# Layout of the token list's values and of the query/key scratch, the place of the table copy, and the queue of the row stores

## The chip, the cores and the metric

The kernel runs on one core of a Trainium2 chip. The metric is the device time of one execution in microseconds (us). Engines are named as the profile names them: PE (TensorE), DVE (VectorE), ACT (ScalarE), POOL (GpSimd), SP (SyncE).

## The reference

The input is 32 images of 128 channels and 110 x 110 pixels in float32. Each image is normalised over its channels. A 7 x 7 convolution with dilation 5 over all channels gives one map; its sigmoid of gelu is the importance of each pixel. The 768 most important pixels of an image become tokens: scaled by the importance, with a position added, they go through one attention layer of 8 heads, two layer norms and a small feed-forward part, and their rows replace those of the image. All rows then pass a mixture of experts, in which each of 64 experts takes its 8 best rows of an image, and the result is added.

```
flat = imp[:, 0].reshape(B, -1)
_, idx = jax.lax.top_k(flat, K)          # K = 768 pixels per image
idx = jnp.sort(idx, axis=1)
tokens = jnp.take_along_axis(xf, idx[:, :, None], axis=1)
tokens = tokens + make_pos(H * H, C)[idx]
...
scores = jnp.einsum('bhqd,bhkd->bhqk', q, k_) * (1.0 / np.sqrt(hd)).astype(x.dtype)
attn = jax.nn.softmax(scores, axis=-1)
...
xf = xf.at[jnp.arange(B)[:, None], idx].set(t2)
```

## The kernel before, in words

Four phases follow one another: the token phase (`token_phase`, some 8,400 us of the span), the pick phase, the expert phase and the finish phase. Only the token phase is touched.

The token phase is a software pipeline over the 32 images. Round n holds up to five images at once: image n (`kn`) is read and turned into pixel rows, image n-1 (`kd`) gets its importances and the search for the 768th value, image n-2 (`kl`) gets its list of tokens, its gather and its projections, image n-3 (`ka`) its attention and feed-forward part, image n-4 (`kp`) is only waited for. Rounds 4 to 31 are a hardware loop; those before and behind it are written out.

Every engine walks the same round in three parts.

**Max part**, 48 steps: PE multiplies queries and keys (L1064), DVE reduces each result to its maxima (L870). Between them PE runs the convolution of image n-1 (L969), POOL scales the maps (L414, L430), ACT spreads rows of image n-1 (L503).

**Exp part**, 48 steps n = 0 to 47: PE computes scores (L1094), ACT takes their exp (L551), PE multiplies by the values (L1038, `weigh`, at odd n). PE's order is written by hand: at n = 3, 8, 13, ... 43 (`SEARCH_AT`) it sums the counts of one step of the search (`totals`, L978), and at n = 17, 22, 27, 32 (`LIST_AT`) it runs parts of `the_list` (L997), matmuls of one-hot rows with the list values `RH`. DVE goes through the nine search steps in its own order: `compare(i)` (L704 to L707), then for image n-2 `list_steps` (L748 to L752) at i = 0, `list_values` (L755 to L758) at i = 1, three `one_hots` (L767) at each i from 2 to 5, `read_list` at i = 6, then `narrow(i)` (L713 to L715), which waits for PE's totals. `one_hots` has two buffers, so the third of a step waits for PE's first matmuls of that step's `the_list`. Ahead of i = 3 and i = 6 stand `heads_out` 0 and 1 (L840, L841), behind the loop 2 and 3. When `read_list` has ended (L790), POOL issues twelve indirect gathers (L441, L444) and six indirect scatters (L450).

The list values stand in `RH`, a bf16 view of 30 columns of `PG`, 110 pixels of a partition apart by 452 bytes; `bone` says which of six blocks of 128 a pixel's place lies in. Before, both are walked block by block, with the pixel h as the innermost index.

**Dense part**, 28 groups of four pixel rows: PE waits for x load g (L350, ring of five buffers `XR`), turns it and multiplies it (L957, L958); ACT copies the results out (L486, L488) and spreads the last 42 rows of image n-1, DVE takes statistics (L647). Between the groups lie the projections and feed-forward parts. At group 8 DVE splits queries and keys into three bf16 parts (`split`, L824 to L826); POOL stores them to the scratch tensor `parts` (L458, two transfers) and loads them back by head into `QS` and `KS` (L463, twelve transfers, each into 16 partitions).

**The queues.** SP issues, in this order in a round: x loads 0 to 4; `copy_rows` (L362), a 6 MB copy of image n-2's rows from `current` to `table` in DRAM; `store_rows` 0 of image n-1 (L316); five gate stores (L369); `store_rows` 1; then x loads 5 to 27, each waiting for the group five before it; then two small stores (L391, L395). ACT issues `store_rows` 2, 3 and 4 ahead of its groups 1, 8 and 15 (`STORE_AT`). ACT's dense part waits for the gate stores before group 0 (L557), and for row store b of the image before it overwrites those rows of `XT` (L485).

```
STORE_AT = {1: 2, 8: 3, 15: 4}
...
if kl is not None:
    copy_rows(kl, ka)
if kd is not None:
    store_rows(sp, "sp_held", kd, 0)
    for b in range(5):
        store_gate(kd, b)
    store_rows(sp, "sp_held", kd, 1)
for g in range(XRING, GROUPS):
    if kn is not None:
        load(kn, g)
```

## Time and profile before

| what | value |
|---|---|
| median of three runs | 10719.09 us (10704.6 to 10722.5) |
| the profiled execution | 10740.92 us, span 10739.3 us |
| granted share of the TensorE clock over the span | 0.724 |
| busy: PE, PE weight loads, DVE, ACT, POOL | 7265.1, 4659.8, 6357.3, 4959.9, 2144.2 us |
| DMA queues of SP, of POOL and of ACT: share of 16 engines' span | 28.9%, 8.8%, 8.6% |

The span is the profiled execution from its first to its last instruction, and busy times are sums over it. PE's clock is granted by a throttle, at full or at half speed, and 0.724 is its mean. A view by stretches gives busy time, clock and DMA share of each stretch; the timeline lists instructions in order of time and says in brackets how long an engine sat idle before one and who ended that.

### The profile page before, as it was taken

How to read it: one execution, taken by the hardware profiler on the slowest of the kernel's cores; microseconds unless marked ns; L12 is line 12 of the kernel's file. 1: busy time of each engine (PE TensorE's matmuls, PEld its weight loads, DVE VectorE, ACT ScalarE, POOL GpSimd, SP SyncE). 2: the span in 40 equal slices, each digit the busy share in tenths (PEclk: the TensorE clock that was granted, in tenths of full speed). 3: DMA queues.
4: the chain of work that ended last, by engine and by line, in shares of the span. 5: the costliest groups of instructions: out<-in, count | busy, mean ns of one | idle time of the engine just before them, and what ended most of it. 6: DMA issues, size and time to landing. Idle time of an engine off the chain costs nothing. (4 is left out here: it accounts for less than half of the span.)

```text
span 10739.3 us, 151677 instructions
## 1 busy us (share of the span) xinstructions
PE 7265.1 (68%) x44262; PEld 4659.8 (43%) x44262; DVE 6357.3 (59%) x14744; ACT 4959.9 (46%) x9025; POOL 2144.2 (20%) x2069
## 2 busy tenths in 40 slices
PE   4677776667667766676667667776677545767766
PEld 4344444344434443333434344443342334666665
DVE  5666666666666666666666666666666586233332
ACT  5454444444444444444444444444452685133333
POOL 1211121111122111221111111122111121222221
PEclk7777777777777777777777777777776776677775
DMA  5343444444444333344443333333332455478888
GB/s 156 103 110 103 109 109 106 107 108 105 109 113 110 101 101 101 102 107 106 106 105 101 101 101 101 101 103 103 102 101 68 157 194 171 155 304 315 314 309 308
DMA packets 1243730, 1472.34 MB, mean 137 GB/s; under 512 B 483228, under 2 KB 1044639, under 8 KB 1238711
## 3 DMA queue, kind: packets, MB, share of 16 engines
q1 hardware_dynamic: 874518, 938.57, 28.9%
q0 software_dynamic: 77360, 205.50, 8.8%
q10 hardware_dynamic: 291056, 318.54, 8.6%
q8 instruction: 393, 6.44, 0.3%
q14 instruction: 403, 3.29, 0.1%
HBM read 872.39 MB, written 793.38 MB: 155 GB/s over the span
## 5 line engine op out<-in xcount | busy, mean ns | idle before, releaser
L551 ACT ACTIVATE pmem<-pair 128x768 f32<-128x768 f32 x1536 | 1208.0, 808 | 1762.1 <-PE pair L1094 1164.8
L870 DVE TENSOR_REDUCE mx<-pair 128x1 f32<-128x768 f32 x1536 | 1421.0, 953 | 493.5 <-PE pair L1064 379.2
L503 ACT ACTIVATE XT<-XT,Bn,A 110x128 f32<-110x128 f32 x3520 | 1496.4, 488 | 121.9 <-issue 83.4
L1064 PE MATMUL pair<-kmem,qmem 96*128 96x384 bf16 x3072 | 1071.7, 446 | 590.6 <-DVE mx L870 381.2
L957 PE MATMUL bank<-K,XR 128*110 128x128 f32 x3520 | 1048.0, 298 | 368.9 <-DMA XR<-in_x 342.2
L1094 PE MATMUL pair<-qmem,kmem 99*128 99x384 bf16 x3072 | 949.0, 421 | 514.6 <-ACT pmem L551 304.3
L958 PE MATMUL bank<-WGc,XR 128*110 128x113 f32 x7040 | 1224.2, 278 | 0.0
L647 DVE BATCH_NORM_STATS2 ST<-XT 110x6 f32<-110x128 f32 x3520 | 744.1, 279 | 688.3 <-ACT XT L486 647.8
L958 PEld LDWEIGHTS bank<-WGc,XR 128*110 128x110 f32 x7040 | 1131.2, 196 | 16.8 <-issue 16.8
L486 ACT ACTIVATE XT<-bank 110x512 f32<-110x512 f32 (+1 forms) x896 | 528.5, 590 | 1031.5 <-PE bank L958 1015.8
L1672 ACT ACTIVATE OT<-bank 128x440 f32<-128x440 f32 x704 | 508.0, 768 | 1001.9 <-PE bank L1784 711.9
L1784 PE MATMUL bank<-K,FT 110*128 110x110 f32 x3520 | 608.3, 339 | 449.5 <-DMA FT<-table 238.5
L1038 PE MATMUL bank<-pmem,V 128*32 128x384 f32 x6144 | 892.0, 664 | 3.9 <-ACT pmem L551 3.9
L1064 PEld LDWEIGHTS pair<-kmem,qmem 96*128 96x128 bf16 x3072 | 258.1, 112 | 1238.5 <-DVE mx L870 997.7
L1094 PEld LDWEIGHTS pair<-qmem,kmem 99*128 99x128 bf16 x3072 | 266.6, 120 | 1194.7 <-ACT pmem L551 795.0
L1595 DVE COPY OT<-bank 128x440 f32<-128x440 f32 x352 | 330.4, 939 | 757.9 <-PE bank L1784 541.0
L1784 PEld LDWEIGHTS bank<-K,FT 110*128 110x128 f32 x3520 | 499.4, 190 | 555.4 <-issue 292.1
L957 PEld LDWEIGHTS bank<-K,XR 128*110 128x110 f32 x3520 | 510.9, 145 | 456.2 <-issue 408.8
L441 POOL DMA_INDIRECT X1n<-current,curi x192 | 206.2, 1074 | 2430.9 <-DVE gstep L790 2097.8
L969 PE MATMUL bank<-PG,K 110*110 110x105 f32 (+3 forms) x3136 | 657.2, 360 | 12.8 <-POOL PG L414 12.8
L414 POOL TENSOR_TENSOR PG<-PG,moments 110x770 f32<-110x770 f32 x224 | 340.9, 1551 | 1577.1 <-DVE moments L679 1577.1
L969 PEld LDWEIGHTS bank<-PG,K 110*110 110x110 f32 x3136 | 582.2, 206 | 59.3 <-issue 30.0
(278 smaller groups left out, 11603.1 us busy)
## 6 DMA issues: line engine op xcount, KB each, us to landing
table<-current SPq DMA_DIRECT2D x32, 6050.0 KB, 22.3
FT<-table SPq DMA_DIRECT2D x352, 550.0 KB
out<-OT ACTq DMA_DIRECT2D x352, 550.0 KB
XR<-in_x SPq DMA_DIRECT2D x864, 220.0 KB, 3.5
current<-XT ACTq DMA_DIRECT2D x96, 1210.0 KB
GR<-glog SPq DMA_DIRECT2D x384, 256.0 KB, 6.6
glog<-PG SPq DMA_DIRECT2D x160, 605.0 KB
current<-XT SPq DMA_DIRECT2D x64, 1210.0 KB
```

Source lines behind the costliest of these rows:

```text
L486: a_.activation(XT[:, 4 * g:4 * g + n, :], PD[g % 2][0:H, 0:n * C].rearrange("p (a c) -> p a c", a=n), ACT.Copy).then_inc(S["xt_copied"], 1)
L503: ins = a_.activation(XT[:, h, :], XT[:, h, :], ACT.Identity, bias=Bn[:, h:h + 1], scale=A1[:, h:h + 1])
L551: a_.activation(PR[n % 4][:, :, :], halves(PS[n % 2]), ACT.Exp).then_inc(S["exp_done"], 1)
L647: step(v.bn_stats(ST[:, h, :], XT[:, h, :]))
L870: v.tensor_reduce(mx[:, n:n + 1], halves(PS[n % 2]), AX.XY, ALU.max).then_inc(S["max_read"], 1)
L957: t.transpose(PD[g % 2][0:H, j * C:(j + 1) * C], xs, ident)
L958: ins = t.matmul(PO[g % 2][0:H, j * MAPS:(j + 1) * MAPS], xs, WGc[:, :], start=True, stop=True)
L969: ins = t.matmul(PO[0][0:H, lo:hi], K[0:H, C_SH + DIL * j:C_SH + DIL * j + H], PG[:, lo + d:hi + d, i * TAPS + j], start=(n == 0), stop=(n ...
L1038: ins = t.matmul(PD[g % 2][32 * j:32 * j + 32, 0:HALF], V[:, kc, 4 * (g // 2) + j, :], PR[(2 * m + j // 2) % 4][:, j % 2, :], start=(kc == ...
L1064: ins = t.matmul(PS[n % 2][:, a, 0:HALF], QS[0:KROWS, h, q * 128:(q + 1) * 128], KS[0:KROWS, h, a * HALF:(a + 1) * HALF], start=True, stop ...
L1094: ins = t.matmul(PS[n % 2][:, a, 0:HALF], KS[:, h, kc * 128:(kc + 1) * 128], QS[:, h, (g % 2) * HALF:(g % 2 + 1) * HALF], start=True, stop ...
L1784: ins = t.transpose(ps[part][:, j * H:(j + 1) * H], FT[n % RING][:, a + j, :], K[0:H, C_ID:C_ID + H])
```

## The change

Six edits, all in the token phase.

- `RH`, `bone` and the operations of `list_values` are walked pixel by pixel, with the block as the innermost index; the values and their places stay. The subtraction of `list_steps` reads `steps` transposed.
- PE runs `the_list` two blocks at a time at n = 14, 16, 19, 21, 24 and 26. DVE builds four one-hots at each of i = 2, 3, 4, and `read_list` stands at i = 5. `heads_out` 0, 1, 2 stand behind the list work of i = 3, 6, 8.
- SP waits for the last `max_parts` of image n-3, which DVE signals at the start of the exp part, before it issues `copy_rows`. The row and gate stores stay behind it.
- Row stores 2, 3, 4 go to SP, ahead of x loads 6, 13 and 20.
- The scratch tensor is laid out part by part, in the order that the loads read, so each load reads one contiguous piece of DRAM; the stores become six transfers instead of two.

```diff
-        RH = RHf.rearrange("p h (j b) -> p j b h", b=6)
+        RH = RHf.rearrange("p h (j b) -> p h j b", b=6)
...
-        bone = moments[:, :, :].rearrange("p a h -> p (a h)").bitcast(BF16).rearrange("p (b h) -> p b h", b=6)
+        bone = moments[:, :, :].rearrange("p a h -> p (a h)").bitcast(BF16).rearrange("p (h b) -> p h b", b=6)
...
-        LIST_AT = {17: (0, 3), 22: (3, 6), 27: (6, 9), 32: (9, NA)}
+        LIST_AT = {14: (0, 2), 16: (2, 4), 19: (4, 6), 21: (6, 8), 24: (8, 10), 26: (10, NA)}
...
                 if kl is not None:
+                    if ka is not None:
+                        sp.wait_ge(S["max_parts"], at(ka, 4, 4))
                     copy_rows(kl, ka)
...
                 for g in range(XRING, GROUPS):
+                    if kd is not None and g - XRING in STORE_AT:
+                        store_rows(sp, "sp_held", kd, STORE_AT[g - XRING])
                     if kn is not None:
                         load(kn, g)
...
-                        pool.dma_start(scr["parts"][n, :, :, :], parts).then_inc(S[f"parts_out{n}"], 16)
+                        for part in range(3):
+                            pool.dma_start(scr["parts"][n, part, :, :, :].rearrange("d h n -> h d n"), parts[:, part, :]
+                                           ).then_inc(S[f"parts_out{n}"], 16)
...
-                            pool.dma_start(dst[g * HD:(g + 1) * HD, :, :],
-                                           scr["parts"][n, :, part, :].rearrange("(h d) n -> d h n", d=HD)
+                            pool.dma_start(dst[g * HD:(g + 1) * HD, :, :], scr["parts"][n, part, :, :, :]
...
                 for g in range(GROUPS):
-                    if kd is not None and g in STORE_AT:
-                        store_rows(act, "act_held", kd, STORE_AT[g])
...
-                    step(v.tensor_tensor(bone[:, :, :], steps[:, 0:6, :], steps[:, 1:7, :], ALU.subtract))
+                    step(v.tensor_tensor(bone, steps[:, 0:6, :].rearrange("p m h -> p h m"),
+                                         steps[:, 1:7, :].rearrange("p m h -> p h m"), ALU.subtract))
...
-                    step(v.tensor_scalar(RH[:, 0, :, :], bone[:, :, :], K[0:H, C_W:C_W + 1], None, ALU.mult))
-                    step(v.tensor_tensor(RH[:, 1, :, :], bone[:, :, :], bc(K[0:H, C_HROW:C_HROW + H], [H, 6, H], 1), ALU.mult))
+                    step(v.tensor_scalar(RH[:, :, 0, :], bone, K[0:H, C_W:C_W + 1], None, ALU.mult))
+                    step(v.tensor_tensor(RH[:, :, 1, :], bone, bc(K[0:H, C_HROW:C_HROW + H], [H, H, 6], 2), ALU.mult))
                     for j in range(3):
-                        step(v.tensor_tensor(RH[:, 2 + j, :, :], bone[:, :, :], bc(sp3[:, j, :], [H, 6, H], 1), ALU.mult))
+                        step(v.tensor_tensor(RH[:, :, 2 + j, :], bone, bc(sp3[:, j, :], [H, H, 6], 2), ALU.mult))
...
-                    if ka is not None and i in (3, 6):
-                        heads_out(i // 3 - 1)
                     if kd is not None:
                         compare(i)
...
-                        if 2 <= i < 6:
-                            one_hots(3 * (i - 2), min(3 * (i - 2) + 3, NA))
-                        if i == 6:
+                        if 2 <= i < 5:
+                            one_hots(4 * (i - 2), min(4 * (i - 2) + 4, NA))
+                        if i == 5:
                             read_list()
+                    if ka is not None and i in (3, 6, 8):
+                        heads_out((3, 6, 8).index(i))
                     if kd is not None:
                         narrow(i)
                 if ka is not None:
-                    heads_out(2)
                     heads_out(3)
...
-        "parts": nc.dram_tensor("parts", (2, C, 3, KTOK), BF16, kind="Internal").ap(),
+        "parts": nc.dram_tensor("parts", (2, 3, HD, NH, KTOK), BF16, kind="Internal").ap(),
```

## Rows read from the trace of the kernel before

**Rows 1.** Timeline of SP's queue: start us, us, engine, line, operation, count.

```profile
3988.34 0.61 SPq L362 DMA_DIRECT2D table<-current  x1
...
4043.73 0.36 SPq L316 DMA_DIRECT2D current<-XT  x1
4044.69 22.32 SPq L369 DMA_DIRECT2D glog<-PG  x5
...
4247.61 0.61 SPq L362 DMA_DIRECT2D table<-current  x1
```

**Rows 2.** Stretches, one round's exp and dense parts: length, busy by engine, clock, DMA share, GB/s.

```profile
4053.00:4158.00 105.00, 67.38 (x431) 23.23 (x431) 52.75 (x104) 48.05 (x80) 18.04 (x18) 0.68 0.20 49
4158.00:4244.00 86.00, 65.16 (x453) 56.38 (x451) 60.86 (x237) 51.16 (x110) 7.49 (x14) 0.84 0.64 153
```

**Rows 3.** Timeline of DVE, exp part of that round.

```profile
4064.39 1.81 DVE L755 TENSOR_SCALAR PG<-moments,K 110x660 bf16<-110x660 bf16 x1
...
4068.92 9.69 DVE L758 TENSOR_TENSOR PG<-moments,sp 110x660 bf16<-110x660 bf16 x3
```

**Rows 4.** Timeline of PE, the totals of search steps 2, 3 and 4.

```profile
4081.71 0.53 PE L978 MATMUL bank<-cnt,K 110*110 110x7 f32 x2 [12.15 <-DVE cnt L707]
...
4094.96 0.54 PE L978 MATMUL bank<-cnt,K 110*110 110x7 f32 x2 [2.84 <-DVE cnt L707]
...
4105.23 0.53 PE L978 MATMUL bank<-cnt,K 110*110 110x7 f32 x2 [1.63 <-DVE cnt L707]
```

**Rows 5.** Groups by line and shape, whole span: busy us, mean ns of one.

```profile
L705 DVE TENSOR_TENSOR cmpb<-imp,ths 110x770 bf16<-110x770 f32 x256 | 253.1, 989 | 8.8
...
L751 DVE TENSOR_REDUCE t<-ST 110x110 f32<-110x550 bf16 x32 | 37.0, 1157 | 0.0
...
L750 DVE TENSOR_TENSOR moments<-ST 110x660 bf16<-110x660 bf16 x32 | 18.4, 574 | 1.1
```

**Rows 6.** Stretches within the exp part: as rows 2.

```profile
4088.00:4121.00 33.00, 26.84 (x184) 11.51 (x187) 16.69 (x36) 15.12 (x26) 0.00 (x0) 0.64 0.00 1
...
4139.00:4158.00 19.00, 7.82 (x34) 1.56 (x35) 1.06 (x5) 5.89 (x10) 7.75 (x8) 0.50 0.08 21
```

**Rows 7.** Timeline of POOL: first gather and last scatter of that round.

```profile
4125.95 1.76 POOL L441 DMA_INDIRECT X1n<-current,curi  x1 [74.93 <-DVE gstep L790]
...
4148.20 0.97 POOL L450 DMA_INDIRECT glog<-negt,rowi  x1 [0.31 <-issue]
```

**Rows 8.** Timeline of PE at the end of the exp part.

```profile
4141.83 0.82 PE L1094 MATMUL pair<-qmem,kmem 99*128 99x384 bf16 x2 [6.23 <-issue]
4147.49 0.82 PE L1094 MATMUL pair<-qmem,kmem 99*128 99x384 bf16 x2 [4.84 <-ACT pmem L551]
```

**Rows 9.** The page's DMA issues: count, KB each, median us to landing.

```profile
table<-current SPq DMA_DIRECT2D x32, 6050.0 KB, 22.3
...
XR<-in_x SPq DMA_DIRECT2D x864, 220.0 KB, 3.5
```

**Rows 10.** Stretch with row stores 0, 1 and the gate stores: as rows 2.

```profile
4044.00:4079.00 35.00, 21.48 (x93) 4.55 (x91) 32.94 (x37) 20.03 (x39) 7.02 (x3) 0.65 0.67 161
```

**Rows 11.** Timeline of ACT, dense part: the copies of groups 16 and 17.

```profile
4211.49 0.58 ACT L486 ACTIVATE XT<-bank 110x512 f32<-110x512 f32 x1
4223.85 0.60 ACT L486 ACTIVATE XT<-bank 110x512 f32<-110x512 f32 x1 [11.34 <-PE bank L958]
```

**Rows 12.** Line 463, dense part: duration ns min/median/max, first and last start; landing.

```profile
L463 POOL DMA_DIRECT2D qmem<-parts x6: 530/532/566, 4199.4 to 4202.0; - x6
L463 POOL DMA_DIRECT2D kmem<-parts x6: 530/532/532, 4202.5 to 4205.1; - x6
...
DMA to landing us min/median/max: 4.0/9.4/16.4
```

**Rows 13.** Line 350, the x loads issued from 4204 to 4213: as rows 12.

```profile
L350 SPq DMA_DIRECT2D XR<-in_x x5: 332/333/333, 4204.5 to 4210.3; - x5
...
DMA to landing us min/median/max: 15.2/15.6/16.1
```

More of the change, by code:

```diff
@@ L457, in one @@
                         hold(pool, outer["pool_held"])
-                        pool.dma_start(scr["parts"][n, :, :, :], parts).then_inc(S[f"parts_out{n}"], 16)
+                        for part in range(3):
+                            pool.dma_start(scr["parts"][n, part, :, :, :].rearrange("d h n -> h d n"), parts[:, part, :]
+                                           ).then_inc(S[f"parts_out{n}"], 16)
                     for n, (dst, order) in enumerate(((QS, (0, 0, 1, 1, 0, 2)), (KS, (0, 1, 0, 1, 2, 0)))):
-                        pool.wait_ge(S[f"parts_out{n}"], at(kl, 16, 16))
+                        pool.wait_ge(S[f"parts_out{n}"], at(kl, 48, 48))
                         hold(pool, outer["pool_held"])
                         for g, part in enumerate(order):
-                            pool.dma_start(dst[g * HD:(g + 1) * HD, :, :],
-                                           scr["parts"][n, :, part, :].rearrange("(h d) n -> d h n", d=HD)
+                            pool.dma_start(dst[g * HD:(g + 1) * HD, :, :], scr["parts"][n, part, :, :, :]
                                            ).then_inc(S["heads_in"], 16)
```

## The prediction

> **What bounds the kernel now.** I read the page first: PE is busy for 68% of the span and no other engine for more, so the time lies in waits. SP's queue gives the period: one table copy to the next is 259.3 us [rows 1], and 28 of the rounds are loop rounds of that kind. The view by stretches cuts a round: the exp part takes 105 us with PE busy for 67 and ACT for 48, the dense part 86 us [rows 2]; what is left, some 68 us, is the max part and the turn of the loop. The timelines of the exp part show where its idle time is. DVE's list values take from 4064.39 to 4078.61, 14.2 us [rows 3], and search step 2, queued behind them, keeps PE waiting 12.15 us; step 3 costs it another 2.84 us and step 4 1.63 us [rows 4]. In the last 20 us PE is busy for only 7.8 us in 19 [rows 6], with stops of 6.23 and 4.84 us [rows 8], while POOL issues gathers and scatters from 4125.95 to 4149.17 [rows 7]. In the dense part one stop stands out: PE delivers group 17 11.34 us late [rows 11], for x loads issued from 4204.5 to 4210.3 take 15.2 to 16.1 us [rows 13], against a median of 3.5 [rows 9]. They were issued among the head loads, which run from 4199.4 to 4205.1 + 16.4 = 4221.5 [rows 12].
>
> **List values by pixel.** What is slow today is writing one bf16 per pixel, 452 bytes apart: 3.23 us for 660 elements, 4.9 ns each [rows 3]. A write into consecutive places goes at 989 / 770 = 1.28 ns an element [rows 5], so a far place costs 3.6 ns more. Afterwards six elements lie side by side. Estimate for a product of two tensors: 660 x 1.28 ns, and 110 pixels x 1.5 far places x 3.6 ns, is 0.84 + 0.59 = 1.4 us; the tensor-by-scalar product takes 1.81 today, about half a tensor product, so 0.7. Sum 0.7 + 4 x 1.4 = 6.3 us, **a gain of 7.9**. Bounds: five at the consecutive bf16 rate of 0.57 us [rows 5] make 2.9 (gain 11.3); all as today, gain 0. I take the middle, as runs of six are neither. The Trainium skill (SBUF — State Buffer, Specifications and Door 1) has 16-byte lines of which each crossing costs; by it a run of 12 bytes that often straddles a line touches one or two, which speaks for the same 1.5 places, and the sum would stay.
>
> The subtraction now reads with the pixel as the outer index. The reduction of L751 reads that way at 1157 / 550 = 2.1 ns an element, the subtraction today takes 0.57 us [rows 5]; 660 x 2.1 ns is 1.4 us, **a loss of 0.9** (bounds 0 and 2.3, if both inputs cost). All of it lies in the chain that ends PE's wait of 12.15 us, which is longer than the net gain of 7.0; so it counts in full.
>
> **The list's new places.** PE's waits at steps 3 and 4 come from DVE's third one-hot, which waited for PE's list matmuls four slots later. Now these stand one slot behind the totals, and a fourth one-hot takes the place of the third. PE waits less for counts, but can wait some tenths for a one-hot. Of 4.5 us I take back **a gain of 2.5** (bounds +4.5 and, if four one-hots and `heads_out` outrun PE's five slots, -3). `read_list` stands one search step earlier and the chain in front of it is shorter, so the gathers begin some 25 us earlier. They are then in the middle of the exp part and not at its end. PE hardly advances while they run; I take that stop to move with them: **0** (bounds -6 and +6).
>
> **PE's clock.** The stretch 4088 to 4121 ran at 0.64 of full clock with PE busy for 26.8 us [rows 6]; at full clock that is 17.2, a gain of at most 9.6 us. In 4139 to 4158 it stood at 0.50, behind PE's idleness [rows 6]. With the long wait gone I expect some of it to be granted, and to lose a part behind the gathers: **a gain of 3** (bounds 9.6 and -3, five pairs of steps behind the gathers at half clock). What is late next on this chain is ACT's exp, of which the part has 48 us of work [rows 2].
>
> **The table copy.** It takes 22.3 us [rows 9]. Taken out of the turn of the loop, it leaves the engines' first instructions there alone: **a gain of 1** (bounds 0 and 3; no row shows what it cost). Behind it on SP are row store 0, five gate stores, row store 1: these began at 4043.73 and kept the DMA engines at 0.67 until 4079 [rows 1, 10]. They will begin at about 4057 + 22 and end at about 4114. ACT waits for the gate stores ahead of group 0, now at 4158, later at about 4146: 32 us of cover. If it went, the end of the stores would be the start of the dense part, us for us. The next to wait for the copy is the copy of the next round: free. **0.**
>
> **Row stores on SP.** ACT loses three issues between its groups, off the chain: nothing. The seven stores of SP in 35 us are 5 us each by their equal number of pieces (22 x 110), and 1.24 MB at 161 GB/s is 7.7 us by bytes [rows 10]. x loads 6, 13 and 20 stand behind it in one queue and have four groups' time: 5.8 us at the pace of 4204.5 to 4210.3 [rows 13], 86/28 x 4 = 12.3 at the mean [rows 2]. Store 2 starts a slow stretch with slack, store 3 should be through before the head loads, store 4 will be caught by them and lies in front of load 20. SP's own issues took 22.32 / 5 = 4.5 us where one store stood before another [rows 1]; that is the bound for an issue. **A loss of 1.5** (bounds 0 and 13, below).
>
> **The scratch.** Four more issues on POOL at some 0.53 us each [rows 12] make the head loads begin about 1 us later, and the stop of group 17 ends that much later: **a loss of 1** (bounds 6 and a gain of 11.3, if the head loads became short). Twelve loads of 192 KB in 22.1 us are 107 GB/s [rows 12]. This is what speaks against the layout edit: each load writes 16 partitions before and after. 
>
> **The sum.** -7.9 + 0.9 - 2.5 + 0 - 3 - 1 + 0 + 1.5 + 1 = -11.0 us a round. Rounds with list and attention are 31, fully occupied ones 29: 30 x 11.0 = 330 us. The profiled execution took 10740.9 us, so 10411; it stands 21.8 us above the median of the three runs, so **10389 us**.
>
> **Rivals.**
> - *The exp part gives back what it gets* (0.17). The gathers meet the search's remaining steps, at which DVE and PE wait for each other, and the clock stays at half. For it: the 19 us at 0.50 [rows 6]. Against: at the end of the part they stop everything already. Gain 7.0 + 1 - 2.5 with a loss of 4: 1.5 us a round, 10675.
> - *Head loads become short* (0.07). 11 us more: 22 a round, 10060. For it: contiguous 12 KB pieces. Against: 107 GB/s is a rate that the number of partitions explains.
> - *List values stay slow* (0.07): the write side costs per element, not per far place. -11.0 + 7.9 = -3.1 a round, 10626.
> - *Slower: x loads behind the row stores* (0.11). Place: loads 13 to 16 in SP's queue. If store 3 delays them into the head loads, which start at 4199.4 [rows 12], PE stops at group 13 instead of 17, four groups of 5.8 / 4 us earlier, 5.8 us, and after them waits for store 4, 7.7 us, ahead of load 20: 13.5 us a round. It decides where the dense part loses more than the rest gains, 7.0 + 1 - 1 = 7 us if pacing and clock bring nothing: then +6.5 a round, 10914. For it: loads in the head loads' time are late by 12 us at once. Against: store 3 is under way ahead of group 16 today as well, and that group has no wait in front [rows 11].
> - *That the change does not do what it says* gets nothing of its own: stores, copy and list are moved by the order of the code; what could fail is the price of a far place, the third rival.
>
> **How the numbers follow.** My forecast, 6 to 17 us a round, has 0.58: 10209 to 10539. A measurement of this kernel can tell about 0.2% from no change, 21 us, under 1 us a round. The range takes in the forecast and the rivals at 10626 and 10675 in part: 10190 to 10670. The short head loads and the slower case stay outside, with part of the first rival. Faster 0.82: forecast, short head loads, slow list values and most of the first rival. Same 0.05. Slower 0.13.
>
> **What would show it.** Right: L755 at about 0.7 us and L758 at 1.4 each; PE's wait at step 2 near 5 us; gathers about 25 us earlier in the round; an exp part of 90 to 95 us; the head loads still about 22 us with the stop at one group; the gate stores ended over 20 us before group 0. Wrong: a dense part of over 92 us, an idle wait for x loads at groups 6, 13 or 20, ACT's group 0 waiting for a DMA, or PE's stops with the gathers adding up to much more or less than today.

## The result

The changed kernel takes 9973.19 us (median of 8 runs, 9931.03 to 9998.53) against 10721.96 us of the kernel before beside it (8 runs, 10704.6 to 10732.23): ratio 0.9298, 95% interval 0.928 to 0.9316. That is 749 us less. The forecast was 10389 us, 330 us less, with a range of 10190 to 10670: the direction was right, the gain is over twice what was forecast and the time lies below the range.

### The profile page after: what moved, and what is told of

The parts are those of the page before. It is cut to its first block and busy times, and to the rows that moved or that the text cites. A ratio compares the mean times of both kernels' runs of the same rounds, so it can differ in the third digit from the quotient of the medians.

```text
span 9982.1 us, 151831 instructions
## 1 busy us (share of the span) xinstructions
PE 7124.9 (71%) x44262; PEld 4622.1 (46%) x44262; DVE 6042.0 (61%) x14744; ACT 4959.9 (50%) x9025; POOL 2227.5 (22%) x2197
## 5 line engine op out<-in xcount | busy, mean ns | idle before, releaser
L961 PEld LDWEIGHTS bank<-WGc,XR 128*110 128x110 f32 x7040 | 1134.0, 196 | 11.9 <-issue 11.9
L1041 PE MATMUL bank<-pmem,V 128*32 128x384 f32 x6144 | 854.6, 637 | 17.9 <-ACT pmem L556 17.6
L434 POOL TENSOR_TENSOR PG<-PG,gsc 110x1408 f32<-110x1408 f32 x160 | 408.2, 2586 | 877.1 <-DVE gsc L699 877.1
```

The source lines that it names most:

```text
L961: ins = t.matmul(PO[g % 2][0:H, j * MAPS:(j + 1) * MAPS], xs, WGc[:, :], start=True, stop=True)
L1041: ins = t.matmul(PD[g % 2][32 * j:32 * j + 32, 0:HALF], V[:, kc, 4 * (g // 2) + j, :], PR[(2 * m + j // 2) % 4][:, j % 2, :], start=(kc == ...
```

## The profile after

The list values, in the timeline of DVE, first two search steps of one round (start us, us, engine, line, operation):

```profile
3255.51 1.42 DVE L753 TENSOR_TENSOR moments<-ST 110x660 bf16<-110x660 bf16 x1
...
3261.13 0.39 DVE L759 TENSOR_SCALAR PG<-moments,K 110x660 bf16<-110x660 bf16 x1
3261.43 0.84 DVE L760 TENSOR_TENSOR PG<-moments,K 110x660 bf16<-110x660 bf16 x1
3262.19 2.35 DVE L762 TENSOR_TENSOR PG<-moments,sp 110x660 bf16<-110x660 bf16 x3
```

L753 is the subtraction (L750 before), L759 to L762 are the list values (L755 to L758). A product now takes 0.84 us where it took 3.23 [rows 3], the five together 0.39 + 4 x 0.84 less overlap, 3.4 us for 14.2.

The totals in the timeline of PE, same round:

```profile
3254.66 0.53 PE L981 MATMUL bank<-cnt,K 110*110 110x7 f32 x2 [1.96 <-DVE cnt L710]
...
3267.64 0.36 PE L981 MATMUL bank<-cnt,K 110*110 110x7 f32 x2 [2.22 <-DVE cnt L710]
```

and PE's waits in an exp part (engine, line, releaser: us in total, times, longest), first before, in the one of [rows 4], then in this one:

```profile
PE bank L978 <- DVE cnt L707: 19.3, 5, 12.1
...
PE pair L1097 <- ACT pmem L556: 9.4, 4, 7.5
PE pair L1097 <- issue: 4.5, 3, 3.2
PE bank L981 <- DVE cnt L710: 4.2, 2, 2.2
```

The wait of 12.15 us [rows 4] is 2.22, and those of steps 3 and 4 are gone: 4.2 us of waits for counts where there were 19.3. What is left are stops of up to 7.5 us while POOL gathers and scatters (timeline of POOL, first and last of the 18), from 44 us into the exp part:

```profile
3293.25 1.77 POOL L445 DMA_INDIRECT X1n<-current,curi  x1 [46.28 <-DVE gstep L794]
...
3316.30 0.97 POOL L454 DMA_INDIRECT glog<-negt,rowi  x1 [0.31 <-issue]
```

The stretches answering to [rows 2]: this round's max, exp and dense part, then the exp parts of two other rounds, then 30 us within each of those two, from 20 us after its start (columns as there):

```profile
3191.00:3249.00 58.00, 48.20 (x197) 26.07 (x197) 47.97 (x63) 20.47 (x46) 24.86 (x14) 0.71 0.01 1
3249.00:3327.60 78.60, 59.47 (x429) 21.42 (x428) 42.77 (x104) 47.57 (x79) 18.82 (x18) 0.74 0.57 164
3327.60:3419.60 92.00, 62.69 (x457) 54.49 (x453) 63.87 (x250) 53.81 (x114) 9.77 (x18) 0.87 0.64 154
...
3714.00:3789.00 75.00, 57.14 (x428) 21.07 (x428) 42.69 (x103) 47.65 (x79) 18.59 (x18) 0.78 0.60 172
4170.50:4258.80 88.30, 68.50 (x429) 23.66 (x430) 42.87 (x103) 47.91 (x79) 17.66 (x18) 0.64 0.51 146
...
3734.00:3764.00 30.00, 29.11 (x283) 13.64 (x284) 23.70 (x64) 24.95 (x43) 7.25 (x7) 1.00 0.77 200
4190.50:4220.50 30.00, 30.00 (x215) 13.01 (x214) 18.90 (x50) 16.18 (x28) 1.91 (x2) 0.50 0.77 200
```

**This is the main thing to see.** The exp part has the same work in every round (428 or 429 PE instructions, ACT 48 us), yet takes 75.0 us in one round and 88.3 in another. In the first PE goes through 283 instructions in 30 us with the clock at full, in the second through 215 with the clock at half (1.2 GHz), and it is busy all 30 us. Before, every exp part took 104 to 105 us at 0.66 to 0.68. Now they lie between 74.8 and 88.7.

The two rounds already differ 11 us into the exp part, where the clock comes back from the half level at which the max part ends. In the short round it is still at half there, in the long one it is already full (columns as before):

```profile
3724.60:3726.10 1.50, 1.50 (x8) 0.43 (x4) 1.47 (x3) 0.94 (x3) 0.00 (x0) 0.50 0.77 259
4181.00:4182.50 1.50, 1.42 (x12) 0.27 (x10) 1.47 (x3) 1.50 (x4) 0.00 (x0) 1.00 0.66 226
```

It is so in all 23 rounds read below. Where the clock is full again 12.2 to 12.5 us into the exp part, PE waits 1.2 to 1.3 us for the second count and keeps the full clock to 50 us in 7 rounds of 8. Where it is full again at 9.1 to 10.7 us, PE waits 2.0 to 2.2 us there, and in all 15 rounds the clock falls to half at 19 to 21 us.

In the timeline of SP's queue the copy stands in the exp part, the five gate stores behind it take 38.09 us to issue (22.32 before, [rows 1]), and the twelve head loads still take 22 us (3373.0 to 3378.3 + 16.8 against [rows 12]).

```profile
3253.64 0.61 SPq L362 DMA_DIRECT2D table<-current  x1
3254.79 0.36 SPq L316 DMA_DIRECT2D current<-XT  x1
3255.74 38.09 SPq L369 DMA_DIRECT2D glog<-PG  x5
3294.36 3.66 SPq L316 DMA_DIRECT2D current<-XT  x1
```

The head loads (line view of the dense part, as [rows 12]):

```profile
L469 POOL DMA_DIRECT2D qmem<-parts x6: 487/487/522, 3373.0 to 3375.5; - x6
L469 POOL DMA_DIRECT2D kmem<-parts x6: 487/487/487, 3376.0 to 3378.3; - x6
...
DMA to landing us min/median/max: 4.9/12.7/16.8
```

**The balance of a round.** Cut at the first matmul of each part and averaged over 23 of the loop's rounds (the sums of the stretches' rows):

| us a round | all | max | exp | PE busy in exp | PE idle in exp | dense |
|---|---|---|---|---|---|---|
| before | 259.4 | 61.6 | 104.4 | 66.8 | 37.6 | 93.4 |
| after | 233.4 | 57.9 | 82.1 | 63.2 | 18.9 | 93.5 |
| forecast of the difference | -11.0 | -1 | -12.5 | -3 | -9.5 | +2.5 |
| measured | -26.0 | -3.7 | -22.3 | -3.6 | -18.7 | +0.1 |

## The experiments

The runs of one table below, where it says nothing else, had the same runs of the kernel before beside them. From table to table these took 10724 to 10737 us, so a difference of 10 us or so across tables says nothing.

### The two list edits, alone and together

**e1_values:** the kernel before with `RH` and `bone` by pixel (the diff's first, second and list-step edits). **e2_order:** with `LIST_AT`, four one-hots a step, `read_list` at 5 and the places of `heads_out`. **e3_both:** both. **e4_copy:** only the wait in front of `copy_rows`, so the copy starts in the exp part.

> The kernel before with the list values walked by pixel, and nothing else. Theory: the five operations fall from 14.2 to about 3.5 us and the subtraction rises by 0.9, all of it inside PE's wait at search step 2, so a round loses 9 to 11 us: 10380 to 10440 us. Rival (the clock): with that wait gone PE also keeps its full clock up to the gathers, 15 us or more a round: under 10260 us.

> The kernel before with only the new order of the list: PE's parts at 14 to 26, four one-hots a search step, the list read at step 5, heads_out moved. Theory: it removes PE's waits at steps 3 and 4 and the pace between them, 5 to 9 us a round: 10440 to 10570 us. Rival (the order only pays once the values are fast): under 2 us a round, 10660 to 10720 us.

> Both edits of the list together. Theory that the exp part's 26 us come from DVE's list work alone: 24 to 27 us a round less, 9900 to 9990 us, more than the sum of the two alone, because the clock rises only if no wait is left. Rival (additive, and the rest comes from the queues): the sum of the two alone, about 10150 us.

> The kernel before with only the table copy moved into the exp part. Theory: the max part falls from 61.6 to about 58 us, as in the changed kernel, since the loop's first instruction fetches no longer share the DMA engines with it: 10610 to 10640 us. Rival: the max part fell for another reason (what the round before left behind), no change, 10700 to 10740 us. Third: the stores behind the copy hold something up in the exp part, slower than 10740 us.

| kernel | us | ratio to before, 95% | mean max / exp / dense |
|---|---|---|---|
| e1_values | 10358.03 | 0.9651 (0.9635 to 0.9667) | 61.9 / 91.6 / 93.2 |
| e2_order | 10374.63 | 0.9661 (0.9645 to 0.9678) | 60.5 / 95.5 / 91.0 |
| e3_both | 9905.41 | 0.9219 (0.9184 to 0.9253) | 60.6 / 81.3 / 91.1 |
| e4_copy | 10645.75 | 0.9915 (0.9899 to 0.9932) | 58.0 / 104.4 / 93.5 |

The kernel before stood at 10737.06. The values give 379 us, a little more than theory. The order gives 362 us, 11.7 in each of 31 rounds where the prediction had 2.5 and my new theory up to 9.6: both too low. Together they give 832, more than 379 + 362 = 741. Both list edits alone are faster than the whole change. PE's waits for counts over the span, in the waits view of the kernel before:

```profile
PE bank L978 <- DVE cnt L707: 667.8, 168, 16.5
```

of e1_values:

```profile
PE bank L979 <- DVE cnt L707: 346.8, 168, 13.2
```

of e2_order:

```profile
PE bank L977 <- DVE cnt L707: 508.9, 78, 16.5
```

and of e3_both:

```profile
PE bank L978 <- DVE cnt L707: 196.8, 78, 13.2
```

The order alone takes away 90 of the 168 waits, three a round, and 159 us, 5.1 a round: all of what [rows 4] show at steps 3 and 4. Another 3.4 us a round are stops of PE in the exp part that end on nothing the profile shows, in the waits view of the kernel before:

```profile
PE pair L1094 <- issue: 197.3, 79, 7.7
```

and of e2_order:

```profile
PE pair L1093 <- issue: 90.9, 44, 7.0
```

The max part gives 1.1 and the dense part 2.4. In the dense part PE idles as long as before (28.3 us for 28.2) and is busy for 62.7 us instead of 65.3, so there it is the clock. Some 15 us into the dense part stand eight matmuls of the projections (L1008 before, L1007 in e2). The timeline of PE has them at 5.49 us in the kernel before:

```profile
4172.95 5.49 PE L1008 MATMUL pair<-TT,Wqkv 128*128 128x384 f32 x8 [2.89 <-DVEq L849]
```

and at 2.85 us in e2_order:

```profile
4970.30 2.85 PE L1007 MATMUL pair<-TT,Wqkv 128*128 128x384 f32 x8 [2.99 <-DVEq L849]
```

Over 23 rounds these eight take 5.4 us in the kernel before and 3.7 in e2_order, and the granted clock from 15 to 21 us into the dense part is 0.52 and 0.84. In the first 12 us it is 0.95 and 0.97: the clock does not enter the dense part low, it falls within it. A dense part of 90.3 to 91.4 us comes with every version below that has the list's new order and the old scratch layout (e9 aside, which moves the gathers to its start); the kernel before, e1 and e4, with the old order, have 93.2 to 93.5. That the reason is the gathers' earlier end, 14.3 us ahead of the dense part instead of 8.4, is argued and not shown.

The copy's 3 us a round has a row too, DVE's maxima in the groups by line over the span (busy us, mean ns, idle before and releasers). In the kernel before:

```profile
L870 DVE TENSOR_REDUCE mx<-pair 128x1 f32<-128x768 f32 x1536 | 1421.0, 953 | 493.5 <-PE pair L1064 379.2 <-issue 97.0
```

in e10_spread, which comes below and has the copy at the turn, as before:

```profile
L871 DVE TENSOR_REDUCE mx<-pair 128x1 f32<-128x768 f32 x1536 | 1418.8, 952 | 464.7 <-PE pair L1064 362.0 <-issue 84.2
```

and in e4_copy:

```profile
L872 DVE TENSOR_REDUCE mx<-pair 128x1 f32<-128x768 f32 x1536 | 1418.0, 952 | 399.6 <-PE pair L1066 381.6
```

In e4_copy a wait of some 3.2 us a round, ahead of the third maximum, is gone; it ended on nothing that the profile shows. What it is stays open: in e15_spread_dose, with the copy at the turn of the loop and four more instructions of DVE a round, it has gone as well (0.4 us in all).

### The copy and the stores beside both list edits; runs of two; no scatters

**e5_both_copy:** e3 with the copy's wait. **e6_stores:** e5 with the row stores on SP (all of the change but the scratch layout). **e7_runs2:** e3 with each product walked as `rearrange("p h (c k) -> p c h k", k=2)`, three blocks' pairs one after another, so that only two elements lie side by side. **e8_no_scatter:** e3 without the six scatters that mask the gate rows of the chosen pixels, so those rows keep their values.

> Both list edits and the table copy, with row stores and scratch as before. Theory: the copy's 91 us add to the 832 of the list: 9805 to 9840 us, which would be the fastest version and put the price of the two other queue edits at 130 to 160 us. Rival: the copy's gain is eaten in the exp part, now that this is 23 us shorter and the gate stores end close to its end: 9890 to 9950 us.

> As e5 with row stores 2, 3, 4 on the sync queue too; it is the changed kernel without the new scratch layout. Theory A, the row stores are what costs (x loads stand behind them): about 9930 to 9970, as the changed kernel. Theory B, the scratch layout costs (six small stores, head loads later): about 9820, as e5. Theory C, half each: 9890.

> e3 with the list values written in runs of two bf16 (one 4-byte word) instead of six: blocks 0 and 1 of every pixel, then 2 and 3, then 4 and 5. Theory (what is slow is a lone 2-byte write; whole words are free wherever they lie): 0.84 us an operation as in e3, and e3's time, 9905 us within 0.5%. Rival (every move to a far place costs 3.6 ns): 330 places add 1.2 us to each of four operations and 0.6 to the first, 5 us a round, 10060 us.

> e3 without the six scatters that mask the chosen pixels' gate rows, so the experts choose among rows that should be out. Theory (PE's stop in the exp part lasts as long as POOL issues indirect transfers): POOL's 23 us become 15, the stop of 14 to 16 us falls to 6 to 9, 6 to 8 us a round less: 9660 to 9730 us. Rival (the stop belongs to the gathers' landings or to something else of fixed length): 9880 to 9930 us.

| kernel | us | ratio to before, 95% |
|---|---|---|
| e5_both_copy | 9945.38 | 0.9274 (0.9258 to 0.9289) |
| e6_stores | 9931.04 | 0.9262 (0.9245 to 0.9278) |
| e7_runs2 | 9992.08 | 0.9334 (0.9297 to 0.937) |
| e8_no_scatter | 9762.29 | 0.9101 (0.9076 to 0.9126) |

e5 ends where its rival had it: the copy's gain is lost beside both list edits. The max part shortens by 2.7 us (60.6 to 57.9), and the exp part grows by 3.5 (81.3 to 84.8), PE's busy time there from 63.5 to 65.0. e6 met the number of its theory A (9930 to 9970) but not its reason: against e5 the row stores cost nothing. For e7 the time misleads, the rows don't (groups by line and shape, DVE):

```profile
L762 DVE TENSOR_TENSOR PG<-moments,sp 110x660 bf16<-110x660 bf16 x96 | 75.2, 843 | 0.0
...
L760 DVE TENSOR_TENSOR PG<-moments,K 110x660 bf16<-110x660 bf16 x32 | 27.0, 842 | 0.0
L759 DVE TENSOR_SCALAR PG<-moments,K 110x660 bf16<-110x660 bf16 x32 | 19.7, 617 | 0.0
```

With runs of two a product of two tensors takes 0.84 us as with runs of six; only the product by a scalar is longer, 0.62 for 0.39. So 0.2 us a round of DVE's work separates e7 from e3, and their times differ by 87 us (in the profiled executions, 9947.0 and 9918.9, by 28). There, too, the exp part's mix of long and short rounds sets the time. e8 gives 4.6 us a round for six of eighteen indirect transfers, between the two expectations: PE's idle time in the exp part falls from 17.8 to 11.9 us. So PE's stops go with these transfers, as the prediction assumed.

### Moving pieces of the list work

Four edits of e3_both. **e9_late_read:** `if i == 5` to `if i == 8` ahead of `read_list()`. **e10_spread:**

```diff
-        LIST_AT = {14: (0, 2), 16: (2, 4), 19: (4, 6), 21: (6, 8), 24: (8, 10), 26: (10, NA)}
+        LIST_AT = {19: (0, 2), 21: (2, 4), 24: (4, 6), 26: (6, 8), 29: (8, 10), 31: (10, NA)}
-                        if i == 0:
+                        if i == 1:
                             list_steps()
-                        if i == 1:
+                        if i == 2:
                             list_values()
-                        if 2 <= i < 5:
-                            one_hots(4 * (i - 2), min(4 * (i - 2) + 4, NA))
-                        if i == 5:
+                        if 3 <= i < 6:
+                            one_hots(4 * (i - 3), min(4 * (i - 3) + 4, NA))
+                        if i == 6:
                             read_list()
```

**e11_heads_old:** `heads_out(2)` behind the loop again. **e12_both_parts:** the scratch layout added.

> Both list edits, but the list is read off (and so POOL's twelve gathers and six scatters begin) at search step 8 instead of step 5, some 18 us later in the exp part; nothing else is moved. Against 9905 us with both list edits. Theory A (what the earlier place of POOL's indirect transfers gives is real: PE's stops for which the profile names no releaser fell from 197 us to 68 us in all): most of those 4 us a round come back, the gathers run into the end of the exp part as they did before the change, 10000 to 10060. Rival B (the stop only moves with the gathers, as the prediction had it, and the fall came from other things): 9880 to 9930.

> Both list edits, with the list's DVE work moved one search step later throughout: steps at i = 1, values at i = 2, one-hots at i = 3, 4, 5, read at i = 6, PE's list matmuls five slots later. It sets the list work apart from the first two search steps, where PE still waits about 2 us each for counts. Theory A (each us of DVE's chain ahead of a count is paid by PE, and an unbroken PE keeps its full clock between 20 and 50 us of the exp part): 9800 to 9880. Rival B (the same work waits elsewhere; the gathers are 7 us later; the clock goes down anyhow): 9890 to 9960.

> Both list edits, but the third heads_out stands behind the loop again, as before the change. Against 9905 us. Theory A (the order edit took 2.4 us off the dense part, 93.4 to 91.0, because DVE brings one heads_out less into it and so reaches the split, and POOL the head loads, some 2 us earlier): 9950 to 9990. Rival B (the dense part is shorter for another reason, the earlier token gathers above all): 9890 to 9920.

> Both list edits and the scratch layout alone, with the copy and the row stores as before. Against 9905 us. Theory A (the layout costs what the difference of the full change, 9973, to the same without it, 9931, says: the stores to the scratch land later and the head loads begin later): 9940 to 9975. Rival B (that difference came with the copy or the stores' queue): 9890 to 9920. A gain of over 100 us would mean that contiguous pieces make the head loads short, which the full change did not show.

| kernel | us (lowest to highest) | ratio to before, 95% | mean max / exp / dense |
|---|---|---|---|
| e9_late_read | 10025.42 (9993.26 to 10117.26) | 0.9365 (0.9308 to 0.9422) | 60.3 / 66.4 / 109.3 |
| e10_spread | 9819.3 (9815.31 to 9827.13) | 0.9161 (0.9146 to 0.9177) | 60.6 / 76.7 / 91.3 |
| e11_heads_old | 9978.14 (9940.7 to 10013.98) | 0.9318 (0.9293 to 0.9343) | 60.5 / 82.4 / 91.0 |
| e12_both_parts | 9922.9 (9912.53 to 9971.36) | 0.9255 (0.9239 to 0.927) | 60.3 / 82.6 / 91.2 |

With the gathers moved to the turn from exp to dense part (e9), the exp part loses 14.9 us and the dense part gains 18.2. Of the 14.9 us, 9.9 are idle time of PE and the rest busy time, at a clock of 0.80 for 0.70; of the 18.2 us, 14.6 are idle time. So the gathers carry their stop, some 10 to 15 us, with them wherever they stand. At the turn it shows in part as PE's wait for DVE's last `heads_out` (waits view of e9):

```profile
PE pair L1003 <- DVE U L842: 249.7, 31, 16.6
```

e10_spread is the run that settles most. It does the same work, its gathers begin at nearly the same place (43.4 us into the exp part for 45.5), and its exp part takes 76.5 to 77.0 us in every one of the 23 rounds. Two of them (stretches, as [rows 2]):

```profile
3388.10:3464.60 76.50, 56.28 (x429) 20.79 (x430) 42.70 (x103) 47.56 (x79) 17.35 (x18) 0.80 0.27 66
4759.60:4836.50 76.90, 56.62 (x429) 20.76 (x430) 42.66 (x103) 47.56 (x79) 17.35 (x18) 0.77 0.27 66
```

PE's second wait for counts is gone (142.5 us in 48 waits over the span, for 196.8 in 78), and PE has no stop of over 0.5 us from 6 to 49 us into the exp part. From 13 to 50 us the clock is full in all 23 rounds; one of them, PE alone (length, busy, clock, DMA share, GB/s):

```profile
3401.10:3438.10 37.00, 35.19 (x331) 1.00 0.25 63
```

e11 met its number but not its reason: the dense part stayed at 91.0. e12 lies between. Both are smaller than what the uneven clock does.

### Where the clock is even

Three edits of e10_spread. **e13_spread_copy:** the copy in the exp part. **e14_spread_copy_stores:** e13 with the row stores on SP. **e15_spread_dose:** `list_steps()` at i = 0 and again at i = 1, the same values twice.

> The list work one search step later (9819 us, exp part 76.7 us in every round, clock 0.77 to 0.80) with the table copy in the exp part. Theory A (the copy's 3 us a round were eaten only because the exp part of the other version goes over to half clock in some rounds; here it does not): 9725 to 9760. Rival B (the copy in the exp part slows something there, whatever the clock): 9800 to 9840, with an exp part of 79 us or more in every round. In between, 9770 to 9800, if the shifted start brings some rounds back to half clock.

> As the one before, with row stores 2, 3 and 4 issued by the sync engine among the x loads. Theory A (they cost nothing, as beside both list edits): within 20 us of the version without. Rival B (a cost was hidden by the changing clock): over 30 us more. A gain of over 20 us would mean that ACT's issues of them were on the path.

> The list work one search step later, with list_steps run twice, at i = 0 and again at i = 1: the same values, and 3.8 us more of DVE's time a round, standing in front of the second count, where both list edits have it. Theory A (a wait of some 2 us of PE at the second count, about 15 us into the exp part, decides whether the clock is granted from 20 to 50 us): a time well above its direct price, 9890 to 9990, and an exp part that changes from round to round between 75 and 89 us with clocks from 0.8 to 0.6. Rival B (only the wait itself is paid, at most 2 us a round, with the clock as in the version without): 9819 to 9880, exp part even from round to round.

Then, two edits of these: **e16_spread_full:** e14 with the scratch layout, so the whole change with the list one step later. **e17_spread_copy_heads:** e13 with `heads_out(2)` behind the loop.

> The whole change with the list work one search step later: the version with copy and row stores (9739 us, 0.9075 of the kernel before) with the scratch layout added, so that the layout's price is read where the clock is even from round to round. Theory A (the layout delays the head loads by some 2 us a round and the stop behind them with them, as 9973 against 9931 said): 9765 to 9800. Rival B (that difference was the changing clock's): within 15 us of 9739.

> The fastest version (list work one search step later, copy in the exp part, 9725 us) with the third heads_out behind the loop again. The same edit beside both list edits gave 9978 against 9905, but left the dense part at 91 us. Theory A (that 73 us was the changing clock: here the place of one heads_out, 0.6 us of DVE, is worth under 1 us a round): 9715 to 9750. Rival B (its place is worth 2 us a round by itself): 9775 to 9810.

| kernel | us (lowest to highest) | ratio to before, 95% | mean max / exp / dense |
|---|---|---|---|
| e13_spread_copy | 9725.01 (9717.71 to 9728.5) | 0.9061 (0.9046 to 0.9076) | 57.9 / 76.4 / 91.0 |
| e14_spread_copy_stores | 9739.31 (9733.75 to 9745.35) | 0.9075 (0.906 to 0.909) | 57.9 / 76.6 / 91.2 |
| e15_spread_dose | 9871.44 (9850.75 to 9876.18) | 0.919 (0.9174 to 0.9205) | 58.0 / 81.4 / 90.9 |
| e16_spread_full | 9786.26 (9763.09 to 9798.06) | 0.9111 (0.9096 to 0.9127) | 57.8 / 76.4 / 93.3 |
| e17_spread_copy_heads | 9730.39 (9725.15 to 9736.95) | 0.9065 (0.905 to 0.908) | 58.0 / 76.7 / 90.8 |

e13: the copy's whole gain is there, 94 us, 3.3 us a round. e14: the row stores cost 14 us, 0.5 a round, or less: all four of its runs lie above all four of e13, but the intervals of the ratios overlap. e16: the scratch layout costs 47 us, 1.5 a round, all in the dense part. PE's two waits there, for x loads and for DVE's `sel`, are 232.1 + 173.7 us in e14 and 110.4 + 342.9 in e16, 47.5 more; the head loads begin 44.9 us into it instead of 40.8, 4.1 us later where the prediction had about 1. The waits view of e14:

```profile
PE bank L959 <- DMA XR<-in_x: 232.1, 34, 21.1
...
PE pair L985 <- DVE sel L739: 173.7, 31, 14.0
```

and of e16:

```profile
PE pair L986 <- DVE sel L740: 342.9, 32, 14.0
...
PE bank L960 <- DMA XR<-in_x: 110.4, 48, 20.8
```

e17: the third `heads_out` has no price of its own, so e11's 73 us are left to the uneven clock. e15: the time is below what I expected if the clock went over in most rounds (9890 to 9990) and within what the rival allowed (9819 to 9880), but its second sign speaks for the clock. The exp part is uneven again, 79.0 to 86.5 us; a long and a short round, and 27 us within each, from 28 us after its start:

```profile
2723.30:2809.80 86.50, 66.14 (x429) 22.67 (x430) 46.49 (x107) 48.20 (x79) 17.91 (x18) 0.66 0.24 59
2959.50:3038.50 79.00, 57.37 (x428) 20.91 (x428) 46.24 (x107) 47.76 (x79) 17.39 (x18) 0.79 0.27 64
2751.00:2778.00 27.00, 27.00 (x191) 11.40 (x183) 17.56 (x50) 15.09 (x25) 1.28 (x2) 0.50 0.01 2
2987.00:3014.00 27.00, 25.35 (x245) 11.64 (x244) 20.21 (x57) 21.21 (x35) 6.65 (x7) 1.00 0.07 17
```

More than that, in none of the 23 rounds is the clock full from 13 to 50 us: its mean there is 0.70 in 5 rounds and 0.91 to 0.95 in 18, where e10 has 1.00 in all. The stretch answering to e10's, in the same two rounds:

```profile
2736.20:2773.20 37.00, 33.36 (x255) 0.70 0.24 59
2972.50:3009.50 37.00, 33.63 (x308) 0.95 0.25 63
```

The shortest rounds stand 2.3 us over e10's, which is the wait itself; the mean is 4.7 over. So about half of the dose's price in the exp part is the wait and half the clock. The max part, 2.6 us shorter for the DVE stop named above, hides some of it in the total.

## Why the prediction was wrong

**The bound and the places were right.** PE's wait at search step 2, for DVE's list values, was what to remove; the gathers moved 27.8 us earlier (45.0 us into the exp part for 72.8; forecast 25), the head loads stayed at 22 us with one stop, and nothing was late behind SP's queue. **The sizes failed**, term by term, in us a round:

| term | forecast | measured, and in what |
|---|---|---|
| list values | -7.9 | -10.8 (rows of DVE) |
| subtraction | +0.9 | +0.9 (0.57 to 1.42) |
| list's new places | -2.5 | -5.1 in waits for counts, -11.7 in all (e2) |
| gathers' stop | 0 | it moves with them (e9); PE's other idle time in the exp part fell by about 3.6 |
| PE's clock | -3 | -3.6 of busy time as a mean of uneven rounds; -10.4 where it stays full (e10) |
| table copy | -1 | -2.9 alone (e4), -3.3 in e13, lost beside e3 |
| row stores on SP | +1.5 | 0.5 or less (e14) |
| scratch | +1 | +1.5 (e16, medians); 2.1 by the dense parts of the profiled executions |

- *List values.* The step that failed is "six elements at 1.28 ns and 1.5 far places of 3.6 ns": the first half gives 660 x 1.28 = 0.84 us, which is to the digit what was measured, and the second is zero. The price of the old order was that of a bf16 which is written alone, not of a far jump: e7, with three times as many runs as e1, shows no price of a run at all for a product of two tensors. No run writes single elements close together, so whether a lone write costs less there stays open. By the Trainium skill (SBUF — State Buffer, Specifications) a 16-byte line needs at least two hits for full bandwidth, and each crossing to a new line pays a penalty. The trace agrees with the first half: 0.84 us with two elements side by side, 3.23 with one. It shows nothing of the second, on which the prediction leaned: 330 places (e7) cost as much as 110 (e1), and the measurement decides.
- *The list's places.* The step that failed is taking back 2.5 of 4.5 us for fear of waits for one-hots. All of 4.5 came, and the waits for counts fell from 19.3 us in an exp part to 4.2 where 7.0 + 2.5 = 9.5 less was forecast, 15.1 less measured: 2.9 from the values, 2.7 here.
- *Gathers' stop.* The stop itself moved, as assumed (e8, e9). What the term left out is the rest: 3.6 us of PE's other idle time in the exp part went with the list's new order (e2), and so did 2.4 us of the dense part, where the clock stays higher. The latter paid for the dense part's losses, which were forecast at +2.5: it came to +0.1.
- *Clock.* The mean was nearly right and by luck: I took one number for what is a choice between two courses of a round. Of 10.4 us to be had in PE's busy time (66.8 to 56.5 in e10) the change collects 3.6.
- *Copy.* The term was sized at 1 and is 2.9. The stop that goes with it is in a view of the profile before, 97.0 us at L870 of waits without a releaser. As the stop also goes in e15, with the copy in its old place, the copy is not shown to be its cause.

The sum: the exp part misses by 9.8 (2.9 values, 2.7 places, 3.6 stops, 0.6 clock), the max part by 2.7, the dense part by 2.4; 15 us a round, over some 29 full rounds 435, and 330 + 435 = 765 against 749 measured.

None of the rivals came about. The exp part gave nothing back (22.3 us shorter), the head loads still take 22 us, and the list values take 3.4 us for 14.2. The slower case would have shown as an idle ACT at group 13 and a dense part some 7 us longer; it is 0.1 longer, and e14 prices its edit at 0.5 us a round or less. The sign "a dense part of over 92 us" says nothing here: the prediction's 86 us end at 4244, while the balance above counts to the next max part, 93.4 us before and 93.5 after.

**What stays open.** That PE's wait of some 2 us for the second count, about 18 us into the exp part, brings the clock down is shown from both sides: without it the clock stays full in all 23 rounds (e10), with it put back the clock falls in all 23 (e15), at once or some 9 us later. How long it then stays down is not explained: from 3 to 22 us in e15, up to 30 us in the changed kernel. In the changed kernel the course of a round goes with the moment at which the clock had come back, as shown above, but e3_both has no such clean line: at 11.2 to 11.3 us 5 of 6 rounds keep the full clock, at 12.3 its one round does, and the 13 rounds at 9.9 to 11.1 and the 3 at 11.5 to 11.7 lose it. What ends DVE's 3.2 us stop in the max part is not known either. The fastest version is e13_spread_copy, 9725.01 us, 248 us below the whole change: both list edits, with the list's work one search step later, and the copy in the exp part, nothing else.

## What to carry to other kernels

Read the spread over rounds, not one round: where rounds with the same work differ by 13 us, PE's clock is undecided, and any edit of a few us measured there is mixed with it. Find the version with even rounds first, and price the other edits in it. Two bf16 elements side by side in the innermost write were enough on DVE for a product of two tensors whose runs lie 452 bytes apart; one alone cost nearly four times as much.

## What the runs showed of the hardware

- A bf16 product over 660 elements a partition on DVE: 3.23 us if written one by one 452 bytes apart, 0.84 us in runs of two and in runs of six. A product by a scalar: 1.81, 0.62 and 0.39 us.
- PE can be busy without a gap and still have half the clock for 30 us (215 instructions in 30.00 us at 0.50, against 283 in a like round at 1.00).
- A PE wait of some 2 us can cost the full clock for much longer: from 13 to 50 us into the exp part it is 1.00 in all 23 rounds of e10, without a wait for the second count, and 0.70 to 0.95 in all 23 of e15, with it. In the changed kernel, with it, 7 of 23 rounds keep 1.00.
- Row stores among x loads on the same queue cost 0.5 us a round or less (e14), though five gate stores ahead of them, behind the copy, took 38.09 us to issue.
- The twelve loads into 16 partitions each take 22 us with either layout in DRAM. By the Trainium skill (SBUF — State Buffer, Door 1) the rate of a transfer depends on how many of 16 ports its partitions reach, 104 GB/s for partitions 0 to 15. The mean of the twelve agrees, 12 x 192 KB in 22.1 us being 107 GB/s. Single ones do not: they go to six different groups of 16 partitions, and in one round of the changed kernel, from 3838.4 on, six of them landed within 4.9 us (3847.8 to 3852.7), 0.99 us apart, which is 199 GB/s. So the runs show that the layout in DRAM does not matter here, and leave open what sets the 22 us.
